# Splitting the up weights of six experts between groups of scatters, in a windowed-attention and top-1 mixture-of-experts kernel

## The chip, the cores and the metric

The kernel runs on one core of a Trainium2 chip (trn2). The metric is device time in microseconds (us) for one launch, from the first to the last work of that core. It was timed in three runs: 367.22 us median, 366.11 to 367.94. A further execution was profiled.

## What is computed

The input x is 8 batches of 512 tokens with 128 features, all float32. There are two residual blocks.

```python
x = x + attention(layernorm(x))        # 16 heads of 8, each query sees the last 32 keys
h = layernorm(x)
probs = softmax(h @ w_router)          # 8 columns; 7 experts, column 7 is "no expert"
topk_vals, topk_idx = top_k(probs, 2)  # only the first is used
for each token with topk_idx[0] = e < 7:
    out = 2.0 * topk_vals[0] * ((h @ w_up[e]) * silu(h @ w_gate[e])) @ w_down[e]
shared = (h @ ws_up * silu(h @ ws_gate)) @ ws_down
x = x + out + shared                   # hidden size 512
```

## The kernel before

**Sizes.** The 4096 tokens are NT = 32 tiles of P = 128 rows. A batch b has TPB = 4 tiles, B = 8. E = 8 weight sets are seven experts and the shared one. The tokens sorted by expert fill MT = 38 tiles.

**Stages.** Attention runs until about 150 us of the profiled span. Then the shared hidden layer of batch 0 begins (`shared_up`, `shared_down` on TensorE), and beside it VectorE chooses experts for all tokens and works out at which sorted row each token goes: `find_largest`, `choose_first`, `mark_choices`, `count_choices`, `place_choices`, `place_tokens` (lines 1054 to 1124). The last of them raises `pos_ready`. The shared layer goes on for batches 1 to 7. For each batch and each quarter c of the hidden size TensorE makes two groups of three matmuls (gate: semaphore `g_done`, up: `u_done`), ScalarE takes the silu of the gate (line 790, `silu_done`), VectorE multiplies into hT (line 1030, `h_done`), and TensorE's down matmuls (line 1452) of batch b come behind the first quarter of batch b+1. VectorE adds their result to x (line 1035) and raises `base_done`, once a batch.

**Scatters.** GpSimd sends each token tile to the DRAM tensor `sorted_rows` with one indirect DMA. A row has two halves: the normalised features, and x plus the shared layer's output with gate and token number. The last LATE = 2 batches are sent in halves: their feature half first (8 scatters, line 598), and the other half at the very end. The tiles of batches 0 to 5 are sent whole (24 scatters, line 591), four for a batch, when `base_done` tells that its shared output is in. When all features have landed (`x_scattered`), SyncE loads the first sorted tiles (line 343); when the last halves have landed (`base_scattered`), it loads their base (line 351) and goes on with tile 4. Then the expert tiles run, and each is written out by an indirect DMA (line 623).

**Split weights.** Each weight matrix is needed as a high part (rounded to fp32r) and a low part, whole minus high. `split(n, False)` writes the high part (line 454) and `split(n, True)` waits for it and writes the low part (line 460), both on GpSimd over 128x512 elements. n runs over 2E = 16 matrices: shared gate, shared up, seven gates, seven ups. Those with n below EARLY = 10 are split in the attention stage; the six left are the up weights of experts 1 to 6. TensorE waits for all (`weights_split`, 4E) just ahead of `shared_up(B - 1, NC - 1)`, the last quarter of the shared layer, at about 238 us.

**Order.** Each engine runs its own program in order, and every order is written out by hand; only semaphores tie them. In `low_parts` (line 1020) VectorE makes the low part of xn2T for a batch, and `experts_of_tiles` (lines 1128 to 1134) works out the expert of each sorted tile.

Of the kernel before, what the change touches and what calls it, by code (L numbers as in the profile page):

```python
# [8 lines left out]
def windowed_attention_top1_moe_kernel(  # L9
# [30 lines left out]
    TPB = T // P  # L40
# [7 lines left out]
    E = w_router.shape[1]  # L48
# [20 lines left out]
    with ctx:  # L69
# [11 lines left out]
        def sem(name):  # L81
            return ctx.enter_context(nc.semaphore(name))
# [156 lines left out]
        rows_by_pool, rows_by_act, rows_by_dve = sem("rows_by_pool"), sem("rows_by_act"), sem("rows_by_dve")  # L239
# [127 lines left out]
        def _(pool):  # L367
# [84 lines left out]
            def split_high(e, hi, whole, done):  # L452
                w = slice(e * HID, (e + 1) * HID)
                pool.tensor_copy(hi[:, w], whole[:, w]).then_inc(done, 1)

            def split_low(e, hi, whole, lo, done):
                w = slice(e * HID, (e + 1) * HID)
                split_done[0] += 2
                pool.wait_ge(done, split_done[0] - 1)
                pool.tensor_tensor(lo[:, w], whole[:, w], hi[:, w].bitcast(f32), ALU.subtract).then_inc(done, 1)  # L460

            def split(n, low):

                e = (SHARED, SHARED, *range(NE), *range(NE))[n]
                is_gate = n == 0 or 2 <= n < 2 + NE
                if e == SHARED:
                    pool.wait_ge(shared_in[1 if is_gate else 0], 16)
                else:
                    pool.wait_ge(experts_in[1 if is_gate else 0], 16)
                hi, whole, lo = (gate_hi, gate_flat, gate_lo) if is_gate else (up_hi, up_flat, up_lo)  # L470
                if low:
                    split_low(e, hi, whole, lo, weights_split)
                else:
                    split_high(e, hi, whole, weights_split)
# [68 lines left out]
            EARLY = 5 * PPB  # L543
# [30 lines left out]
            def last_deviations(lo, hi):  # L574

                t = slice(G2 + lo, G2 + hi)
                pool.wait_ge(aggregated, hi)
                then(pool.tensor_scalar(ln_ve[:, t], last_mv[:, lo:hi, 1], 1.0, EPS, ALU.mult, ALU.add))
                pool.tensor_tensor(
                    rstd[:, t], ln_ve[:, t], power[:, 0:1].to_broadcast([P, hi - lo]), ALU.pow  # L580
                ).then_inc(last_rstd, 1)

            last_deviations(0, TPP)
            last_deviations(TPP, TPB)
            pool.wait_ge(rows_by_dve, 1)
            for n in range(EARLY, 2 * E):
                split(n, False)
                split(n, True)

            def scatter(g):  # L590
                pool.indirect_dma_start(  # L591
                    out=sorted_rows, out_offset=bass.IndirectOffsetOnAxis(pos_u[:, g : g + 1], 0),
                    in_=rows[:, g, :, :].rearrange("p a r -> p (a r)"), in_offset=None,
                ).then_inc(x_scattered, 16)

            def scatter_half(g, half, done):
                n = g - (B - LATE) * TPB
                pool.indirect_dma_start(  # L598
                    out=sorted_halves, out_offset=bass.IndirectOffsetOnAxis(half_pos_u[:, half, n : n + 1], 0),
                    in_=rows[:, g, half, :], in_offset=None,  # L600
                ).then_inc(done, 16)

            pool.wait_ge(pads_written, 16 * -(-MT // PADS))
            pool.wait_ge(gates_ready, 1)
            pool.wait_ge(pos_ready, 1)
            for g in range((B - LATE) * TPB, NT):
                scatter_half(g, 0, x_scattered)
            for g in range(NT):
                if g >= (B - 1) * TPB:
                    pool.wait_ge(base_done, g - (B - 1) * (TPB - 1) + 1)  # L610
                elif g % TPB == 0:
                    pool.wait_ge(base_done, g // TPB + 1)
                if g < (B - LATE) * TPB:
                    scatter(g)
                else:
                    scatter_half(g, 1, base_scattered)

# [619 lines left out]
        def _(pe):  # L1237
# [284 lines left out]
            def weights_of(i):  # L1522

                _, starts = nc.values_load_multi_w_load_instructions(
                    tile_at[0:1, i : i + 1], engines=[mybir.EngineType.PE], min_val=0, max_val=(NE - 1) * HID
                )
                return list(starts)
# [90 lines left out]
```

## Time and profile before

| | us |
|---|---|
| median of three runs | 367.22 (366.11 to 367.94) |
| the profiled execution's own time | 365.01 |
| its span, first to last instruction | 363.3 |
| TensorE matmul busy in the span | 316.8 (87%) |
| TensorE weight load busy | 254.6 (70%) |
| VectorE busy | 217.5 (60%) |
| GpSimd busy | 173.4 (48%) |
| ScalarE busy | 155.2 (43%) |

PE is TensorE's matmul, PEld its weight load, DVE VectorE, ACT ScalarE, POOL GpSimd, SPq SyncE's DMA queue. All times below are from the start of the profiled span. Ends of matmuls are modelled, spans of POOL are rough. Where a wait was ended by a semaphore update to which the trace has no instruction that had just ended, the releaser is called "remote"; "issue" means that no such update is known.

### The profile page before, as it was taken

The page shows a single profiled execution, that of the slowest core. Times are in us where ns is not written, and L with a number is a line of the kernel's source. Part 1 is how long each engine was busy: PE and PEld are TensorE (multiplying, and loading weights), DVE is VectorE, ACT ScalarE, POOL GpSimd, SP SyncE. Part 2 cuts the span into 40 slices and gives each one's busy share as a digit, 9 for nine tenths or more (in the row PEclk, how much of TensorE's full clock was granted, in tenths as well). Part 3 has the DMA queues.
Part 4 walks back from the last instruction along what each step waited for, and adds up shares of the span by engine and source line. Part 5 has one row for each costly group of instructions (what it writes and reads, how often), then busy time and mean ns, then how long its engine had stood idle before and what let it go on. Part 6 is the DMA issues. An engine that isn't in the chain of part 4 may idle for free. (4 is left out here: it accounts for less than half of the span.)

```text
span 363.3 us, 12430 instructions
## 1 busy us (share of the span) xinstructions
PE 316.8 (87%) x4978; PEld 254.6 (70%) x4978; DVE 217.5 (60%) x468; ACT 155.2 (43%) x273; POOL 173.4 (48%) x240
## 2 busy tenths in 40 slices
PE   8769898898969898898696799998899999999970
PEld 8646575675637566597684688876788888888860
DVE  6875597887939788589562133343555455555530
ACT  4654353464425575465141122233555555555520
POOL 6542455644537834677377344452433333333331
PEclk9989899999989999999999899999999999999996
DMA  8961222122122211398012111132344333433310
GB/s 216 336 234 51 56 63 62 46 63 54 57 58 57 63 48 48 131 393 252 16 60 105 60 60 61 63 64 60 61 77 81 74 66 69 78 70 74 65 24 0
DMA packets 54457, 32.50 MB, mean 89 GB/s; under 512 B 27376, under 2 KB 48628, under 8 KB 54402
## 3 DMA queue, kind: packets, MB, share of 16 engines
q1 hardware_dynamic: 50832, 25.02, 26.6%
q0 software_dynamic: 2880, 6.43, 5.1%
q8 instruction: 41, 0.67, 0.8%
q10 hardware_dynamic: 690, 0.26, 0.4%
q14 instruction: 14, 0.11, 0.1%
HBM read 13.72 MB, written 11.95 MB: 71 GB/s over the span
## 5 line engine op out<-in xcount | busy, mean ns | idle before, releaser
L623 POOL DMA_INDIRECT out<-y,xn_base x38 | 37.4, 984 | 69.7 <-DVE y L1225 69.7
L1030 DVE TENSOR_TENSOR hT<-psS,PT 128x512 f32<-128x512 f32 x32 | 22.1, 691 | 39.7 <-PE psO L1452 26.5
L1214 DVE TENSOR_TENSOR Pr<-psS,PT 128x512 f32<-128x512 f32 x38 | 26.3, 693 | 29.9 <-issue 20.0
L1559 PE MATMUL psB<-down_sb,Pr 128*128 x304 | 40.4, 276 | 4.2 <-DVE y L1225 3.5
L790 ACT ACTIVATE PT<-psS 128x512 f32<-128x512 f32 x32 | 19.1, 598 | 56.0 <-PE psS L1440 27.8
L1559 PEld LDWEIGHTS psB<-down_sb,Pr 128*128 128x128 f32 x304 | 36.9, 192 | 4.8 <-issue 4.8
L904 DVE TENSOR_REDUCE row_max<-psS 128x16 fp32r<-128x1024 f32 x32 | 37.5, 1212 | 4.5 <-PE psS L1288 4.5
L1319 PEld LDWEIGHTS psO<-VD,PT 128*32 128x32 f32 x2048 | 22.2, 111 | 22.6 <-issue 17.3
L936 DVE STREAM_TRANSPOSE PT<-Pr 128x1024 f32<-128x1024 f32 x32 | 37.4, 1205 | 0.8 <-ACT Pr L710 0.8
L446 POOL TENSOR_TENSOR rows<-rows,proj 128x256 f32<-128x256 f32 x15 | 11.0, 735 | 53.2 <-ACT proj L716 53.1
L710 ACT ACTIVATE Pr<-psS 128x1024 f32<-128x1024 f32 x32 | 32.8, 1024 | 7.8 <-PE psS L1300 7.8
L1319 PE MATMUL psO<-VD,PT 128*32 128x36 f32 x2048 | 26.1, 202 | 9.5 <-DMA VD<-V 5.7
L832 ACT ACTIVATE PT<-psS 128x512 f32<-128x512 f32 x38 | 22.8, 600 | 27.1 <-PE psS L1539 26.3
L591 POOL DMA_INDIRECT sorted_rows<-rows,pos_u x24 | 23.1, 962 | 21.2 <-DVE rows L1035 14.8
L1452 PE MATMUL psO<-down_sb,hT 128*128 128x128 f32 x224 | 28.1, 286 | 4.4 <-DVE hT L1030 4.4
L1452 PEld LDWEIGHTS psO<-down_sb,hT 128*128 128x128 f32 x224 | 27.6, 201 | 5.7 <-DVE hT L1030 5.3
L835 ACT COPY Pr<-psO 128x512 f32<-128x512 f32 x38 | 22.3, 586 | 21.2 <-issue 16.0
L1300 PE MATMUL psS<-row_max,minus_ident 128*128 128x512 f32 x64 | 25.1, 474 | 3.1 <-DVE row_max L904 3.1
L1288 PE MATMUL psS<-Kx,Qx 32*32 32x256 f32 x1024 | 26.0, 401 | 0.0
L598 POOL DMA_INDIRECT sorted_rows<-rows,half_pos_u x16 | 16.9, 1056 | 16.2 <-DVE pos_u L1124 6.4
L1225 DVE SCALAR_TENSOR_TENSOR y<-psB,xn_base 128x128 f32<-128x128 f32 x38 | 13.3, 349 | 18.2 <-PE psB L1559 18.2
L1551 PE MATMUL psO<-ident,Pr 128*128 128x128 f32 x152 | 22.7, 272 | 0.0
(203 smaller groups left out, 681.4 us busy)
## 6 DMA issues: line engine op xcount, KB each, us to landing
sorted_rows<-pad_rows SPq DMA_DIRECT2D x9, 528.0 KB, 5.9
VD<-V SPq DMA_DIRECT2D x120, 36.0 KB, 2.3
xn_base<-sorted_rows SPq DMA_DIRECT2D x38, 66.0 KB
xs<-sorted_rows SPq DMA_DIRECT2D x152, 16.0 KB
rows<-in_L_attn_x SPq DMA_DIRECT2D x8, 256.0 KB, 5.8
gate_sb<-in_L_ffn_w_gate SPq DMA_DIRECT2D x1, 1792.0 KB, 10.5
up_sb<-in_L_ffn_w_up SPq DMA_DIRECT2D x1, 1792.0 KB, 13.9
Kx<-K SPq DMA_DIRECT2D x28, 64.0 KB, 2.4
```

What stands on the lines that cost most here:

```text
L591: pool.indirect_dma_start(out=sorted_rows, out_offset=bass.IndirectOffsetOnAxis(pos_u[:, g : g + 1], 0), in_=rows[:, g, :, :].rearrange("p ...
L623: pool.indirect_dma_start(out=out_list, out_offset=bass.IndirectOffsetOnAxis(tok_u[:, r, :], 0), in_=y[:, r, :], in_offset=None, bounds_ch ...
L710: nc.scalar.activation(Pr[:, half, :], psS[:, half, :], ACT.Exp, scale=SCALE).then_inc(exp_done, 1)
L832: nc.scalar.activation(sg[:, r % 2, :], psS[:, r % 2, 512:], ACT.Silu).then_inc(esilu_done, 1)
L904: nc.vector.tensor_reduce(row_max[:, half, :], s, AX.X, ALU.max).then_inc(max_done, 1)
L936: nc.vector.transpose(PT[:, half, :], Pr[:, half, :]).then_inc(pt_done, 1)
L1214: nc.vector.tensor_tensor(hs[:, r % 2, :], psS[:, r % 2, 0:512], sg[:, r % 2, :], ALU.mult).then_inc(eh_done, 1)
L1288: last = mm(psG[j * BLK : (j + 1) * BLK, g, t * HPG * KEYS : (t + 1) * HPG * KEYS], Qx[r, b % 2, at : at + BLK], Kx[r, b % 2, :, at : at + ...
L1300: last = mm(psG[:, half * GPH + n, :], minus_ident[:, :], m.unsqueeze(2).to_broadcast([P, HPB, KEYS]), start=False, stop=True, skip_group_ ...
L1319: last = mm(psO[g * BLK : (g + 1) * BLK, t, hh * NJ * VW : (hh + 1) * NJ * VW], PT[:, g // GPH, at : at + BLK], VD[:, half * TPP + t, c, : ...
L1452: last = mm(psO[:, 1, k * D : (k + 1) * D], hT[:, c, k * P : (k + 1) * P], down_sb[:, SHARED, c * D : (c + 1) * D], start=(c == 0), stop=( ...
L1559: last = mm(psB[:, 0:D], hsT[:, r % 2, c * P : (c + 1) * P], down_flat[:, bass.ds(start + c * D, D)], start=(c == 0), stop=(c == NC - 1),)
```

## The change

GpSimd's run of six splits, which stood ahead of the scatters and behind a wait for `rows_by_dve`, is taken out together with that wait. A split (high and low part of one matrix) is put behind every fourth scatter instead, until the six are done: two of them among the eight half scatters, then one behind each of the batches 0 to 3.

```diff
             last_deviations(0, TPP)
             last_deviations(TPP, TPB)
-            pool.wait_ge(rows_by_dve, 1)
-            for n in range(EARLY, 2 * E):
-                split(n, False)
-                split(n, True)
 
...
             pool.wait_ge(pos_ready, 1)
+            splits_left = iter(range(EARLY, 2 * E))
+
+            def split_next():
+                n = next(splits_left, None)
+                if n is not None:
+                    split(n, False)
+                    split(n, True)
+
             for g in range((B - LATE) * TPB, NT):
                 scatter_half(g, 0, x_scattered)
+                if g % TPB == TPB - 1:
+                    split_next()
             for g in range(NT):
                 if g >= (B - 1) * TPB:
                     pool.wait_ge(base_done, g - (B - 1) * (TPB - 1) + 1)
@@
                     pool.wait_ge(base_done, g // TPB + 1)
                 if g < (B - LATE) * TPB:
                     scatter(g)
+                    if g % TPB == TPB - 1:
+                        split_next()
                 else:
                     scatter_half(g, 1, base_scattered)
```

## Rows read from the trace of the kernel before

**Rows 1.** Windows: length, busy us of PE, PEld, DVE, ACT, POOL; PE clock; DMA

```profile
172.00:177.00 5.00, 1.96 (x9) 1.10 (x7) 4.69 (x14) 1.29 (x3) 0.00 (x0) 1.00 0.02 5
...
202.00:205.00 3.00, 2.46 (x11) 2.47 (x12) 0.48 (x1) 0.39 (x1) 1.40 (x2) 0.57 0.27 99
```

**Rows 2.** Groups by line, POOL, 157.4 to 171 us: count | busy, mean ns | idle

```profile
L460 POOL TENSOR_TENSOR up_lo<-up_sb,up_hi 128x512 fp32r<-128x512 f32 x6 | 8.3, 1390 | 0.9
L454 POOL CAST up_hi<-up_sb 128x512 fp32r<-128x512 f32 x6 | 4.3, 723 | 1.0 <-DVE rows L1005 1.0
```

**Rows 3.** Timeline of POOL in attention, one low part: start, length, what

```profile
77.54 1.27 POOL L460 TENSOR_TENSOR gate_lo<-gate_sb,gate_hi 128x512 fp32r<-128x512 f32 x1
```

**Rows 4.** Timeline of DVE, 158 to 184 us: start, length, what

```profile
158.50 1.62 DVE L1020 TENSOR_TENSOR xn2T_lo<-xn2T,xn2T_hi 128x512 fp32r<-128x512 f32 x1
...
165.20 1.41 DVE L1075 TENSOR_SCALAR has_expert<-chosen 128x32 f32<-128x32 f32 x1
...
167.58 0.68 DVE L1030 TENSOR_TENSOR hT<-psS,PT 128x512 f32<-128x512 f32 x1
...
176.82 0.68 DVE L1020 TENSOR_TENSOR xn2T_lo<-xn2T,xn2T_hi 128x512 fp32r<-128x512 f32 x1
...
183.20 0.18 DVE L1134 CAST tile_at<-tile_e 128x38 int32<-128x38 f32 x1
```

**Rows 5.** Timeline of PE, 166 to 218 us, idle time ahead in brackets

```profile
166.01 1.07 PE L1452 MATMUL psO<-down_sb,hT 128*128 128x128 f32 x8
...
176.96 3.84 PE L1452 MATMUL psO<-down_sb,hT 128*128 128x128 f32 x32 [1.82 <-DVE hT L1030]
...
184.06 0.50 PE L1438 MATMUL psS<-xn2T_hi,gate_lo 128*128 128x512 f32 x1 [0.45 <-DVE hT L1030]
...
190.45 0.47 PE L1438 MATMUL psS<-xn2T_hi,gate_lo 128*128 128x512 f32 x1
...
198.85 0.40 PE L1440 MATMUL psS<-xn2T_hi,gate_hi 128*128 128x512 f32 x1
...
202.53 5.40 PE L1452 MATMUL psO<-down_sb,hT 128*128 128x128 f32 x32 [2.59 <-DVE hT L1030]
207.69 0.48 PE L1438 MATMUL psS<-xn2T_hi,gate_lo 128*128 128x512 f32 x1
...
216.87 0.47 PE L1438 MATMUL psS<-xn2T_hi,gate_lo 128*128 128x512 f32 x1
...
217.42 0.40 PE L1440 MATMUL psS<-xn2T_hi,gate_hi 128*128 128x512 f32 x1
```

**Rows 6.** Timeline of ACT: the silu behind two of these gate matmuls

```profile
204.61 0.60 ACT L790 ACTIVATE PT<-psS 128x512 f32<-128x512 f32 x1 [4.35 <-remote]
...
217.85 0.60 ACT L790 ACTIVATE PT<-psS 128x512 f32<-128x512 f32 x1 [4.37 <-PE psS L1440]
```

**Rows 7.** Timeline of POOL, 177 to 233 us: scatters

```profile
177.20 1.42 POOL L598 DMA_INDIRECT sorted_rows<-rows,half_pos_u  x1 [6.41 <-DVE pos_u L1124]
...
202.74 0.96 POOL L591 DMA_INDIRECT sorted_rows<-rows,pos_u  x1 [0.30 <-issue]
209.64 0.96 POOL L591 DMA_INDIRECT sorted_rows<-rows,pos_u  x1 [5.93 <-DVE rows L1035]
...
231.80 0.96 POOL L591 DMA_INDIRECT sorted_rows<-rows,pos_u  x1 [0.30 <-issue]
```

**Rows 8.** Timeline of SyncE's DMA queue: loads of sorted features

```profile
234.24 8.69 SPq L343 DMA_DIRECT2D xs<-sorted_rows  x16
...
251.33 7.55 SPq L343 DMA_DIRECT2D xs<-sorted_rows  x16
```

**Rows 9.** Timeline of DVE: the first, second and fifth sorted tile turned

```profile
238.94 0.30 DVE L1138 STREAM_TRANSPOSE xT<-xs 128x128 f32<-128x128 f32 x1
...
239.82 0.30 DVE L1138 STREAM_TRANSPOSE xT<-xs 128x128 f32<-128x128 f32 x1
...
254.58 0.31 DVE L1138 STREAM_TRANSPOSE xT<-xs 128x128 f32<-128x128 f32 x1 [4.04 <-DMA xs<-sorted_rows]
```

## The prediction

> **What bounds the kernel now.** I read the table of windows first, then the timelines of VectorE, TensorE and GpSimd over the stretch that the change touches (157 to 234 us), then the first loads of sorted tiles. The chain that ended last holds only the final write here, so the bound has to be read stage by stage.
>
> From about 162 to 177 us VectorE sets the pace: in the last 5 us of it TensorE works 1.96 us, VectorE 4.69 [rows 1], and TensorE's down matmuls at 176.96 had waited 1.82 us for VectorE's hT [rows 5]. From 177 us TensorE sets it. A batch of the shared layer takes 216.87 - 207.69 = 9.18 us [rows 5] with no gap in it. One batch is different: from 190.45 to 207.69 us it takes 17.24 us [rows 5], 8.06 more. The reader is to see why in two rows. The gate matmul that begins at 198.85 ends at 199.25 [rows 5], but ScalarE's silu, which waits for its semaphore alone, begins at 204.61 and was released by a "remote" update [rows 6]: the signal is 5.3 us late. In an ordinary batch the gate ends at 217.82 [rows 5] and its silu begins at 217.85 [rows 6]. TensorE, starved by the late signals, then gets a lower clock (mean 0.57 from 202 to 205 us [rows 1], so mostly 1.2 GHz), and its down matmuls take 5.40 us [rows 5] against 3.84 at full clock, 1.6 us of the 8.06.
>
> This stretch coincides with GpSimd's longest train: 20 scatters with nothing between them, from 177.20 to 203.70 us, the last 12 of them whole rows [rows 7]. Afterwards POOL waits 5.93 us for `base_done` [rows 7] and sends four at a time, and no signal is late. Whether the train makes the signals late is the question on which this change turns.
>
> **Part 1: the splits leave the choice of experts.** Six high parts of 723 ns and six low parts of 1390 ns go from 157.5 to 170.8 us [rows 2]. POOL then waits for positions until 177.20 [rows 7], so for GpSimd they were free. They cost VectorE something. `low_parts` took 1.62 us beside them and 0.68 without [rows 4], 0.94 more. The small has_expert operation took 1.41 us [rows 4] for 32 elements a partition, where another small one takes 0.18 [rows 4]: 1.2. With smaller excesses on some others (an estimate: half of these two, 1.1 us) VectorE would have up to 3.3 us less work. But most of this can't be used: VectorE's next product, at 167.58 [rows 4], waits for TensorE's down matmuls of batch 0, which end at 166.01 + 1.07 = 167.08 [rows 5], on an engine that was busy throughout. So the chain moves by at most 167.58 - 167.08 = 0.5 us; less the hand-over (some 0.1) I take 0.4, with bounds 0 and 0.5. From there to `pos_ready` VectorE is busy without a gap and carries it on: first scatter at 176.8.
>
> **Part 2: the splits come in among the scatters.** A low part alone takes 1.27 us [rows 3], a high part at most the 0.72 of rows 2; with the gaps of waits around them I take 2.2 us for a split, bounds 2.0 and 2.6. Six are 13.2 us on POOL's queue. What stands behind each is the next scatter. The slots are behind tiles 27 and 31 (halves), 3, 7, 11 and 15, so the last split is over some 15 us ahead of TensorE's wait for `weights_split`; that cover is never at risk.
>
> If TensorE keeps its old times, these 13.2 us are hidden by POOL's old waits: 5.93 us ahead of batch 3 [rows 7] and, with four scatters in a 9.18 us batch, twice 9.18 - 3 x 1.27 - 0.96 = 4.4 ahead of batches 4 and 5, in all 14.7. The room is 1.5 us, plus the 0.4.
>
> VectorE also meets the first split again. That split begins when four halves are out, about 182.4 us of the old time line, and there VectorE runs `experts_of_tiles` (its last operation takes 0.18 at 183.20 [rows 4]) and then `low_parts`. TensorE waited 0.45 us at 184.06 for a product behind these operations [rows 5], so a delay there is paid in full. Its bounds: 0, and 1.2 as for has_expert above. I take 0.4, since only one split stands there now. The products and residuals of later batches read PSUM and one SBUF tile; such operations kept 0.68 us beside the splits (167.58 [rows 4]), so I cost the other five splits at nothing for VectorE. The first and second part cancel: 0.4 - 0.4 = 0.
>
> The measured 1.62 against 0.68 us agrees with a rule of the Trainium skill, SBUF — State Buffer (Two physically separate sides): the port pair that VectorE and GpSimd share is locked for a whole instruction, also when a VectorE operation has two SBUF inputs. By that rule a single collision could hold the small operations at 183 us for a whole low part, which is the upper bound above, and the sum would then be 0.8 us worse.
>
> **Part 3: the long train is cut.** Now there are never more than four scatters in a row, with 2.2 us of pause. If that cures the late signals, TensorE is up to 8.06 us earlier from batch 3 on, but POOL is not. Its 20 scatters up to the slot after 202.74 took 204.01 - 177.20 = 26.8 us; 12 more at 1.27 are 15.2; with the splits and a start at 176.8 the last whole scatter ends at 176.8 + 26.8 + 15.2 + 13.2 - 0.3 = 231.7 us, against 231.80 + 0.96 = 232.76 [rows 7]: 1.1 us earlier, no more. The features of all sorted tiles hang on it. A load takes from its first issue to its use 254.58 - 251.33 = 3.25 us when the use waits for it [rows 8, 9]. The first load began at 234.24 [rows 8], so the first tile could have been used at 237.5, and was at 238.94 [rows 9]: 1.4 us of room. For the second tile, 4 of 16 issues of 8.69 us, that is 2.2 us, later [rows 8], the room at its turn (239.82 [rows 9]) is only some 0.2 to 0.6. VectorE's last product of the shared layer stands behind this second turn, and on it hang the base sums, the last eight scatters, the base loads and then tile 4, for which everything waited at 254.58 [rows 9]. So the gain is capped at 1.1 + 0.4 = 1.5 us, bounds 0.7 and 2.3 (split 2.2 give or take 0.1, the 0.4 of the room). What stops the rest of the 8 us is then POOL: the transfer of the last features becomes late where TensorE was.
>
> Beyond it there is a cost: a TensorE that is through with its shared layer near 231 us would sit idle for some 5 us until the first tile comes. In the trace of before the fall to the lower clock cost 1.6 us after such a stretch; that could take the whole cap back. I take it as not paid at the point and keep it for the range: already half a cure (4 us) reaches the cap with little idle time.
>
> **Sum.** 0 for parts 1 and 2, minus 1.5 for part 3. The profiled execution's 365.01 us becomes 363.5; it was 2.2 below the median of the runs, so against the median 367.22 I forecast 365.7.
>
> **The rivals.** *The train of scatters is not the cause, or pauses of 2.2 us don't cure it.* For it: DMA engines are lightly used there (share 0.27 [rows 1]). Then 0, from -0.4 to +1.2: 366.8 to 368.4. A rule of the Trainium skill, SBUF — State Buffer (Practical consequences), says that a DMA never contends with a compute engine. By it the transfers could not hold up TensorE, and this rival would be the outcome; a late semaphore is, however, not a late operand, so no row here decides it.
>
> *Slower: late signals with every group that comes soon behind another.* The groups of four that were harmless had more than 4 us of pause ahead; the new ones have 2.2 until POOL has caught up with TensorE, at about batch 4. Then not one batch but two run at up to 17.24 us. A full second one would be 8 us; POOL meets `base_done` sooner when TensorE is late, which brings the long pauses back, so I take half: +4, 371.2 us. It decides if signals are late already in the groups of batches 1 to 3.
>
> *Faster than the cap.* The first scatters stretch beside VectorE's `low_parts` (1.42 us against 0.96 [rows 7], three such among eight), 1.4 us in all; should they and the two gaps around each split be shorter than I took, the last features come up to 1.5 us sooner: -3, 364.2 us.
>
> *The change does not do what it says.* The list has six splits and eight slots, so all are made, two within the half scatters; I give this nothing.
>
> **How the numbers follow.** The capped gain (-1.5) has 0.42; no cure 0.20; slower by late signals 0.22; beyond the cap 0.16. A measurement of this kernel tells about 0.5%, 1.84 us, from no change. Of the capped case a third lies beyond that: faster 0.14 + 0.16 = 0.30; same 0.28 + 0.17 = 0.45; slower 0.22 + 0.03 = 0.25. The range goes from 363.6, a little under the case beyond the cap, to 371.0, nearly the price of the slower one. The likeliest case's own range is 364.9 to 366.9.
>
> **What would show each step.** The profile after should show `low_parts` at 158 us at 0.7 us and has_expert near 0.2, VectorE idle for the first time ahead of the product at about 167.2, the first scatter near 176.8, and the splits in the four-scatter gaps at about 2.2 us each. Part 3 is right if no silu waits for a "remote" release between 190 and 205 us, POOL has no wait for `base_done` ahead of batches 3 to 5, and the last whole scatter ends near 231.7. It is wrong if batch intervals above 10 us remain, or if there is more than one of them. A first split that hits `experts_of_tiles` would show as a gap of TensorE of over 0.45 us near 184.

## The result, and the profile after

| | before | changed |
|---|---|---|
| median (range) us | 366.2 (362.55 to 368.38), 10 runs | 361.76 (359.63 to 363.49), 10 runs |
| profiled execution's own time, us | 365.01 | 358.81 |
| its span, us | 363.3 | 357.1 |

The ratio is 0.9893, with a 95% interval from 0.985 to 0.9936: the kernel became faster by 1.1% (0.6% to 1.5%), 2.3 to 5.5 us, about 3.9. (Ratios, here and below, leave out the executions more than 1.5% slower than their kernel's fastest, so they differ a little from the quotient of the medians.) The forecast was 365.7 us with a range of 363.6 to 371.0, a gain of 1.5 us. The time came out below the whole range. The forecast was counted from 367.22 us, the median of three runs; the median of the ten is 366.2. That is 1.0 us of the miss; the larger part is the gain itself, 3.9 us instead of 1.5.

The two profiled executions differ by 6.2 us, and about half of that isn't the change's. VectorE's last normalisation before the changed stretch begins at 156.36 us before and at 153.22 after, so the attention stage alone was 3.14 us shorter. In the trace of before TensorE has a stretch at a granted clock of 0.51 (half, 1.2 GHz) from 103.4 to 106.9 us, which the trace of after lacks. That is from one execution to another, as nothing is changed there: in another execution of the changed kernel (experiment 7) the same normalisation begins at 157.25 us, 4 us later. Below, a **net** difference is one with these 3.14 us taken off.

**The choice of experts.** VectorE's timeline after (start, length, what, idle time before). Lines above 1000 stand 8 lines later than before.

```profile
155.37 0.68 DVE L1028 TENSOR_TENSOR xn2T_lo<-xn2T,xn2T_hi 128x512 fp32r<-128x512 f32 x1
...
161.26 0.40 DVE L1083 TENSOR_SCALAR has_expert<-chosen 128x32 f32<-128x32 f32 x1
...
164.07 0.69 DVE L1038 TENSOR_TENSOR hT<-psS,PT 128x512 f32<-128x512 f32 x1 [1.67 <-PE psO L1460]
...
180.06 0.97 DVE L1136 TENSOR_TENSOR past<-tile_row,rows_end 128x228 f32<-128x228 f32 x1
...
181.48 0.43 DVE L1141 TENSOR_SCALAR tile_e<-tile_e 128x38 f32<-128x38 f32 x1
```

The low part takes 0.68 us where it took 1.62 [rows 4], has_expert 0.40 where it took 1.41 [rows 4]. VectorE has done its work early and waits 1.67 us, until 164.07, for TensorE's down matmuls. At 180.06 it is the other way round: `past` takes 0.97 us beside GpSimd's first split, where it took 0.39 before.

**GpSimd.** Timeline of POOL after: the first group of halves with its split, one later group, the end of the train, and the first of the last eight halves.

```profile
173.50 1.41 POOL L594 DMA_INDIRECT sorted_rows<-rows,half_pos_u  x1 [20.11 <-DVE pos_u L1132]
...
178.70 0.63 POOL L454 CAST up_hi<-up_sb 128x512 fp32r<-128x512 f32 x1
179.48 1.30 POOL L460 TENSOR_TENSOR up_lo<-up_sb,up_hi 128x512 fp32r<-128x512 f32 x1 [0.15 <-POOL up_hi L454]
180.93 1.00 POOL L594 DMA_INDIRECT sorted_rows<-rows,half_pos_u  x1 [0.16 <-issue]
...
188.58 1.00 POOL L587 DMA_INDIRECT sorted_rows<-rows,pos_u  x1 [0.16 <-issue]
...
192.43 0.97 POOL L587 DMA_INDIRECT sorted_rows<-rows,pos_u  x1 [0.30 <-issue]
193.41 0.62 POOL L454 CAST up_hi<-up_sb 128x512 fp32r<-128x512 f32 x1
194.18 1.28 POOL L460 TENSOR_TENSOR up_lo<-up_sb,up_hi 128x512 fp32r<-128x512 f32 x1 [0.15 <-issue]
195.62 1.01 POOL L587 DMA_INDIRECT sorted_rows<-rows,pos_u  x1 [0.16 <-issue]
...
225.67 0.97 POOL L587 DMA_INDIRECT sorted_rows<-rows,pos_u  x1 [0.30 <-issue]
229.81 0.97 POOL L594 DMA_INDIRECT sorted_rows<-rows,half_pos_u  x1 [3.17 <-DVE rows L1043]
```

A split takes a gap's place: from the end of the scatter at 193.40 to the next at 195.62 are 2.22 us, where 0.30 stand without a split, so it adds 1.92. POOL never waits for `base_done` before the end of the whole scatters; it is the last to arrive, as forecast. The second split, beside VectorE's `low_parts`, takes longer: 2.83 us from scatter to scatter.

**TensorE and ScalarE.** The windows of after, columns as in [rows 1], and under them ScalarE's timeline with the first silu behind the down matmuls in each of five batches.

```profile
190.00:205.00 15.00, 15.00 (x87) 12.94 (x86) 6.30 (x10) 4.78 (x8) 12.49 (x13) 1.00 0.22 81
202.00:205.00 3.00, 3.00 (x19) 2.59 (x18) 0.85 (x2) 1.19 (x2) 2.48 (x3) 1.00 0.12 45
```

```profile
190.17 0.60 ACT L798 ACTIVATE PT<-psS 128x512 f32<-128x512 f32 x1 [4.36 <-PE psS L1448]
...
199.37 0.60 ACT L798 ACTIVATE PT<-psS 128x512 f32<-128x512 f32 x1 [4.38 <-issue]
...
208.55 0.60 ACT L798 ACTIVATE PT<-psS 128x512 f32<-128x512 f32 x1 [4.37 <-PE psS L1448]
...
217.95 0.60 ACT L798 ACTIVATE PT<-psS 128x512 f32<-128x512 f32 x1 [4.38 <-PE psS L1448]
...
228.20 0.60 ACT L798 ACTIVATE PT<-psS 128x512 f32<-128x512 f32 x1 [5.43 <-PE psS L1448]
```

TensorE is busy for all 15 us and at full clock, 1.00, where it had 0.57 from 202 to 205 us [rows 1]. The steps from silu to silu are 9.20, 9.18 and 9.40 us: the batch of 17.24 us [rows 5] is gone. The last step is 10.25: about 1 us late again. It lies beside the one train of more than four that the change leaves, eight whole scatters from 216.70 to 226.64 us, behind the last split.

**The sorted tiles.** VectorE's timeline after: the second and the fifth tile turned, and the first base sum.

```profile
233.19 0.31 DVE L1146 STREAM_TRANSPOSE xT<-xs 128x128 f32<-128x128 f32 x1 [0.93 <-DMA xs<-sorted_rows]
...
235.33 0.29 DVE L1210 TENSOR_TENSOR rows<-rows,psO 128x128 f32<-128x128 f32 x1 [1.25 <-issue]
...
247.10 0.31 DVE L1146 STREAM_TRANSPOSE xT<-xs 128x128 f32<-128x128 f32 x1 [2.98 <-DMA xs<-sorted_rows]
```

The second tile now waits for its transfer, at 233.19 against 239.82 [rows 9]: 6.63, net 3.49 us. The fifth is at 247.10 against 254.58 [rows 9]: net 4.34. At the end of the span 3.1 are left. A window of after shows where part of it went back:

```profile
248.80:252.20 3.40, 3.40 (x12) 2.71 (x12) 1.58 (x5) 0.90 (x2) 1.15 (x2) 0.50 0.40 73
```

That is half clock again, behind 2.14 us in which TensorE idled, until the fifth tile was there.

### The profile page after: what moved, and what is told of

It is laid out like the page before. It is cut to its first block and busy times, and to the rows that moved or that the text cites. A ratio compares the mean times of both kernels' runs of the same rounds, so it can differ in the third digit from the quotient of the medians.

```text
span 357.1 us, 12429 instructions
## 1 busy us (share of the span) xinstructions
PE 317.5 (89%) x4978; PEld 256.6 (72%) x4978; DVE 214.9 (60%) x468; ACT 154.4 (43%) x273; POOL 172.1 (48%) x240
## 5 line engine op out<-in xcount | busy, mean ns | idle before, releaser
L594 POOL DMA_INDIRECT sorted_rows<-rows,half_pos_u x16 | 15.9, 995 | 28.4 <-DVE pos_u L1132 20.1
L1308 PE MATMUL psS<-row_max,minus_ident 128*128 128x512 f32 x64 | 24.3, 462 | 2.8 <-DVE row_max L912 2.7
```

The lines of the kernel that those rows point to most:

```text
L1308: last = mm(psG[:, half * GPH + n, :], minus_ident[:, :], m.unsqueeze(2).to_broadcast([P, HPB, KEYS]), start=False, stop=True, skip_group_ ...
```

## The experiments

The theory: a train of scatters with no pause in it makes TensorE's signals late, and pauses prevent that. The rivals: the freed choice of experts brings the gain; the bytes or the kind of the scatters do the harm, not the lack of pauses; or the slow batch comes by chance. Every ratio below is against the kernel before in runs on the same chip.

**1. The kernel before once more**, unchanged, one execution.

> The kernel before, unchanged, profiled once more. If the late signals of TensorE (batch interval 17.2 us instead of 9.2, ScalarE and VectorE released by remote updates) belong to the train of 20 scatters, they stand here again, between the ninth scatter and the last of batch 2, and cost some 8 us. If they were a chance of the one profiled execution, the batch interval is 9.2 to 10 us here.

367.57 us. ScalarE's timeline:

```profile
198.91 0.60 ACT L790 ACTIVATE PT<-psS 128x512 f32<-128x512 f32 x1 [13.18 <-PE psS L1440]
203.13 0.60 ACT L790 ACTIVATE PT<-psS 128x512 f32<-128x512 f32 x1 [3.62 <-remote]
```

The late signals are no accident: they stand in the same batch, and in a worse form: it takes 21.18 us from its first gate matmul to that of the next, 12.0 too many instead of 8.06. TensorE's first gate behind the down matmuls ended at 190.06, and its silu begins at 198.91, 8.9 us late. (The releaser named is the second gate, which happened to end at 198.57.)

**2. Pauses alone.** The kernel before, its splits left in the choice, with three memsets of an otherwise unused tile (2.0 us in all) where the change puts each split.

```diff
+            paused = [0]
+
+            def pause():
+                for _ in range(3 if paused[0] < 18 else 0):
+                    paused[0] += 1
+                    pool.memset(idle[:, :], 0.0).then_inc(idled, 1)
+                    pool.wait_ge(idled, paused[0])
+
...
+                if g % TPB == TPB - 1:
+                    pause()
```

> The kernel before with its six splits still in one run during the choice of experts; GpSimd only fills a small unused tile (three memsets, some 2.1 us) where the changed kernel has its splits, six times. Theory 1 (the uncut train makes TensorE's signals late): late signals vanish, the last whole scatter ends some 3 us sooner after the start of the train than it would if it still waited for base_done, time 0.5 to 1.1% below before, nearly all of the change's gain. Rival (the gain comes from VectorE freed of the splits during the choice): the time is that of before plus 0 to 0.5%, and the late signals stay.

360.37 us, ratio 0.9869 [0.976, 0.9979]. ScalarE's timeline has the first silu behind each batch's down matmuls, the last of them behind the eight-scatter train at the end:

```profile
188.40 0.60 ACT L804 ACTIVATE PT<-psS 128x512 f32<-128x512 f32 x1 [4.37 <-PE psS L1454]
...
197.59 0.60 ACT L804 ACTIVATE PT<-psS 128x512 f32<-128x512 f32 x1 [4.37 <-PE psS L1454]
...
215.96 0.60 ACT L804 ACTIVATE PT<-psS 128x512 f32<-128x512 f32 x1 [4.37 <-PE psS L1454]
...
228.72 0.60 ACT L804 ACTIVATE PT<-psS 128x512 f32<-128x512 f32 x1 [7.60 <-remote]
```

Work that does nothing brings what the change brings: 1.3%, a little more than the 0.5 to 1.1% expected. The splits matter only as pauses.

**3. The choice freed, the train uncut.** The changed kernel, with all six splits in one run behind batch 2.

```diff
             for g in range((B - LATE) * TPB, NT):
                 scatter_half(g, 0, x_scattered)
-                if g % TPB == TPB - 1:
-                    split_next()
...
-                    if g % TPB == TPB - 1:
-                        split_next()
+                    if g == 3 * TPB - 1:
+                        for _ in range(EARLY, 2 * E):
+                            split_next()
```

> The changed kernel with all six splits in one run behind the scatters of batch 2, so the train of 20 scatters is uncut and the choice of experts is free of splits. Theory 1: late signals are back, the batch interval is some 17 us; the six splits (12 us) then stand ahead of batch 3 and are over about when its base is ready; time within 0.3% of before. Rival (the freed choice gives the gain): 0.8 to 1.1% below before.

366.99 us, ratio 1.0089 [1.0006, 1.0173]. The late signals are back in ScalarE's timeline:

```profile
192.41 0.60 ACT L797 ACTIVATE PT<-psS 128x512 f32<-128x512 f32 x1 [4.38 <-remote]
200.43 0.60 ACT L797 ACTIVATE PT<-psS 128x512 f32<-128x512 f32 x1 [7.43 <-remote]
```

The time is 0.9% above before, where within 0.3% was expected. The freed choice by itself gains nothing. With experiment 2 both halves of the change are told apart: the gain belongs to the cuts.

**4. How long must a pause be?** The kernel of experiment 2 with one memset (0.65 us) a pause, in seven places.

```diff
-                for _ in range(3 if paused[0] < 18 else 0):
+                for _ in range(1 if paused[0] < 7 else 0):
```

> The kernel before with the splits in the choice of experts, and behind each group of four scatters up to batch 4 (seven places) one memset of some 0.65 us in place of three (2.0 us at six places). Theory 1a (any cut of the train is enough): no late signals, the last whole scatter is set by TensorE again or ends 6 to 8 us sooner than with long pauses; time 1.2 to 2% below before. Rival 1b (the pause must be long enough for the backlog of the four scatters to drain): late signals are back, batch intervals above 12 us, time within 0.5% of before.

364.42 us, ratio 0.9904 [0.9844, 0.9963]. ScalarE's timeline:

```profile
195.47 0.60 ACT L804 ACTIVATE PT<-psS 128x512 f32<-128x512 f32 x1 [0.81 <-issue]
203.82 0.60 ACT L804 ACTIVATE PT<-psS 128x512 f32<-128x512 f32 x1 [7.75 <-remote]
206.69 0.60 ACT L804 ACTIVATE PT<-psS 128x512 f32<-128x512 f32 x1 [2.27 <-remote]
...
214.91 0.60 ACT L804 ACTIVATE PT<-psS 128x512 f32<-128x512 f32 x1 [3.31 <-PE psS L1454]
```

From 195.47 to 214.91 are 19.44 us for what takes 4.97 + 9.19 = 14.16 undisturbed, so 5.3 are lost, where the train without pauses lost 8.06. The signals become late about a batch later than before: a short pause puts the late signals off and doesn't stop them. The time, 1.0% below before, fits neither expectation (1.2 to 2% below, or within 0.5%). It is about the changed kernel's, though 5.3 us are lost. Of the 8.06 us 2.8 are gained back here, and nothing caps them (the last whole scatter comes 2.3 us earlier); in the changed kernel all are, and GpSimd's queue lets 3.0 us through. The table behind experiment 12 shows this.

**5. Two memsets (1.3 us)** at the same seven places (`2 if paused[0] < 14`), one execution.

> The kernel before with two memsets (1.3 us) behind each group of four scatters, seven places. Theory 1b (a backlog that grows with each scatter and drains in pauses): between the short pauses (onset of late signals after some 13 scatters, 5 us lost) and the long ones (none in groups of four), so late signals begin later or cost under 3 us.

359.75 us. Every batch from 189.59 to 226.33 us takes 9.15 to 9.23 us and no silu has a remote release. So no signal is late in this stretch, which is less than the expectation allowed for. In these executions the pause that suffices behind four scatters lies between 0.65 and 1.3 us.

**6. The last train cut too.** The changed kernel with the split between the two groups of halves moved behind batch 4.

```diff
             for g in range((B - LATE) * TPB, NT):
                 scatter_half(g, 0, x_scattered)
-                if g % TPB == TPB - 1:
+                if g == NT - 1:
                     split_next()
```

> The changed kernel with the split between the two groups of half scatters moved on by one place, so that the splits stand behind the eight halves and behind batches 0 to 4: GpSimd's work is the same, and no train of whole scatters is longer than four. Theory 1: the late signals of the changed kernel at 221 to 228 us (its train of eight whole scatters) vanish too, eight halves in a row do no harm; time 0 to 0.5% below the changed kernel, 1.0 to 1.6% below before. Rival (what counts is the number of scatters in a row, half or whole): late signals of some us in the first train, time 0.5 to 1% below before.

361.21 us, ratio 0.9839 [0.9721, 0.9958]. No silu up to 228 us is late by more than 0.2 us, not even beside the eight halves that now go in one train. But the first tile comes no sooner. VectorE's timeline at this tile, and two lines of TensorE's:

```profile
233.38 0.31 DVE L1146 STREAM_TRANSPOSE xT<-xs 128x128 f32<-128x128 f32 x1 [3.95 <-DMA xs<-sorted_rows]
```

```profile
234.48 0.79 PE L1545 MATMUL psS<-gate_hi,xsT 128*128 x1 [4.38 <-issue]
...
236.19 5.15 PE L1584 MATMUL psO<-down_sb,hT 128*128 128x128 f32 x32
```

Attention took 2.12 us longer in this execution than in that of the changed kernel. Counted from its end, the last whole scatter and the first tile come within 0.2 us of the changed kernel's. TensorE is through with its part sooner and idles 4.38 us; its granted clock is 0.50 from 232.1 to 239.0 us, and the last down matmuls take 5.15 us instead of 3.84.

**7 and 8. The changed kernel and that of experiment 6 again, timed side by side.**

> The changed kernel, unchanged, timed beside the other runs of this call. Theory 1 expects 0.8 to 1.3% below before.

> The kernel with a split behind the eight halves and behind batches 0 to 4 once more, beside the changed kernel. Its shared layer has no late signals, but the last whole scatter ends 2 us later than in the changed kernel, and everything hangs on that. So theory 1 expects it within 0.4% of the changed kernel; if the late signals of the changed kernel near its end cost time of their own, it is 0.5% below it.

The changed kernel: 359.76 us, ratio 0.9813 [0.9751, 0.9874], 1.9% below before where 0.8 to 1.3% was expected. The other: 361.8 us, ratio 0.9892 [0.9846, 0.9938]. The cure of the last late signal gains nothing: the other kernel is 0.6% slower by the medians, where 0.4% either way was expected. POOL's queue sets the end of the whole scatters in both. The freed time of TensorE becomes idle time (4.96 us ahead of the first tile), and behind it the granted clock is about half from 230.1 to 237.0 us, as in experiment 6. That is the cap of the prediction at work, and the cost that it named beside it. In the second execution of the changed kernel the late last silu is there again, with a step of 10.27 us.

**9. Shorten POOL's queue instead.** Two of the six splits go back to the choice; of the four others one stands behind the eight halves and one behind each of the first three groups of six whole scatters.

```diff
             last_deviations(TPP, TPB)
+            pool.wait_ge(rows_by_dve, 1)
+            for n in range(EARLY, EARLY + 2):
+                split(n, False)
+                split(n, True)
...
-            splits_left = iter(range(EARLY, 2 * E))
+            splits_left = iter(range(EARLY + 2, 2 * E))
...
-                if g % TPB == TPB - 1:
+                if g == NT - 1:
                     split_next()
...
-                    if g % TPB == TPB - 1:
+                    if g % 6 == 5:
                         split_next()
```

> Two of the six splits are back in the choice of experts, where VectorE has slack; the other four stand behind the eight halves and behind every sixth whole scatter. GpSimd's train is 4 us shorter. If six whole scatters between pauses of 1.9 us still do no harm, the last whole scatter ends 3 to 4 us sooner and the time is 0.5 to 1% below the changed kernel. If six are too many, late signals come back and it is 0 to 1% above the changed kernel.

357.78 us, ratio 0.977 [0.9717, 0.9823], the lowest median of all. That is 0.55% below the changed kernel in the same set of runs, where 0.5 to 1% was expected. Its interval overlaps that of the changed kernel, so a gain of 2 us over it is likely, not shown. Counted from the end of attention, the last whole scatter ends 2.9 us sooner than in the changed kernel. POOL has caught up with TensorE, as its timeline shows at batch 5, where it waits for `base_done` again:

```profile
221.80 0.96 POOL L591 DMA_INDIRECT sorted_rows<-rows,pos_u  x1 [1.18 <-DVE rows L1047]
```

Trains of six with a pause of 2.2 us between them made no signal late.

**10. Bytes or pauses? A long train of half scatters.** The kernel before with LATE = 8: all 32 tiles are sent in halves, the 32 feature halves first and without a pause. Twelve base halves, of batches 0 to 2 whose sums were already in, follow without a pause too, so the train has 44 half scatters, from 175.82 to 232.5 us. The full result is computed.

```diff
-    LATE = 2
+    LATE = 8
```

> The kernel before with LATE at 8: all 32 tiles are sent in halves, first 32 feature halves in one uncut train, then the other halves as the bases come. GpSimd has 24 scatters (30 us) more and the time is 5 to 15 us longer for it. If the bytes of whole rows (4224 B packets) make the signals late, the 32 halves in a row do no harm: every batch of the shared layer takes 9.2 us during them. If it is the count of scatters in an uncut train, the batches from the tenth scatter on take far more than 9.2 us, over the whole of it.

398.62 us. ScalarE's timeline:

```profile
194.90 0.60 ACT L790 ACTIVATE PT<-psS 128x512 f32<-128x512 f32 x1 [9.25 <-remote]
199.16 0.60 ACT L790 ACTIVATE PT<-psS 128x512 f32<-128x512 f32 x1 [3.66 <-remote]
...
238.71 0.60 ACT L790 ACTIVATE PT<-psS 128x512 f32<-128x512 f32 x1 [22.07 <-remote]
...
249.74 0.60 ACT L790 ACTIVATE PT<-psS 128x512 f32<-128x512 f32 x1 [4.37 <-PE psS L1440]
```

Half the bytes in each scatter, and it is worse. The lateness begins no later than with whole rows: the down matmuls that end 13.5 us into the train are signalled 4.1 us late here (they end at 189.29, VectorE's product that waits for them begins at 193.54 us) and 1.1 us late in the kernel before (190.69 and 191.95), counting 0.13 us for an undisturbed hand-over. A few us behind the end of the train the steps are regular again. The time is 29.6 us above the kernel before in the same set of runs, where 5 to 15 us were expected for the 24 scatters more; the rest came with the late signals.

**11. The same with pauses**, three memsets (1.9 us in all) behind every fourth of the 32 feature halves. The edit is that of experiment 2 and LATE = 8 together, with 24 memsets instead of 18.

> The kernel before with all 32 feature halves sent first, as in the run of the 32-half train (there the train was gapless, the time 398.62 us, and one silu was released 22 us late), but with a pause of three memsets (together about 1.9 us) of a scratch tile behind every fourth half. The full result is computed. Theory (the length of a train without pauses delays TensorE's signals): no remote release later than 1 us, silus 9.2 us apart batch by batch, and a time near or below that of the kernel before, 362 to 368 us, although 32 halves and eight pauses are sent in 32 x 1.27 + 8 x 1.9 = 56 us. Rival (sending halves, or the number of scatters ahead of the base halves, is what costs): a time above 385 us and releases over 5 us late.

398.35 us, ratio 1.0789 [1.0705, 1.0874]. The signals came as the theory had it, the time did not. First ScalarE's timeline, beside the paused train (176.5 to 232 us):

```profile
190.68 0.60 ACT L804 ACTIVATE PT<-psS 128x512 f32<-128x512 f32 x1 [4.37 <-PE psS L1454]
...
199.85 0.60 ACT L804 ACTIVATE PT<-psS 128x512 f32<-128x512 f32 x1 [4.38 <-PE psS L1454]
...
227.38 0.60 ACT L804 ACTIVATE PT<-psS 128x512 f32<-128x512 f32 x1 [4.37 <-PE psS L1454]
```

The first step is 9.17 us, and the three to the last line 9.18 each. Then, behind the last pause, the 32 base halves follow, and they go without one, from 232.59 to 272.7 us. VectorE's timeline beside them:

```profile
248.99 0.29 DVE L1216 TENSOR_TENSOR rows<-rows,psO 128x128 f32<-128x128 f32 x1 [6.12 <-remote]
259.54 0.29 DVE L1216 TENSOR_TENSOR rows<-rows,psO 128x128 f32<-128x128 f32 x1 [10.27 <-remote]
...
267.94 0.69 DVE L1228 TENSOR_TENSOR Pr<-psS,PT 128x512 f32<-128x512 f32 x1 [7.91 <-remote]
...
277.80 0.69 DVE L1228 TENSOR_TENSOR Pr<-psS,PT 128x512 f32<-128x512 f32 x1 [8.24 <-remote]
```

Within one execution the same kind of scatter harms without pauses and not with them. The time missed for another reason. The expectation counted 56 us for the first 32 halves and forgot the other 32, another 40 us on POOL's queue, and the fifth tile has to wait for the end of them. From its first scatter to its last POOL needs 96 us here, where it needed 71 in the kernel before (177.20 to 248.2). That alone is 25 us; pauses in the second train would have made it more.

**12. The kernel of experiment 10, timed without a profile.**

> The same kernel as that of the 32-half train, now timed without a profile too. If the late signals belong to the kernel and not to the act of profiling, the unprofiled runs take 390 to 405 us, 25 to 40 us above the kernel before. If the profiler's own records make TensorE's signals late, they take 362 to 375 us.

The three executions without a profile took 399.73, 404.33 and 405.65 us, a profiled one 407.74; ratio 1.091 [1.0798, 1.1022]. The loss isn't made by the profiling.

**All by one measure.** Attention lasts differently long from execution to execution, so the table counts from the start of VectorE's last normalisation (156.36 us before, 153.22 changed) to the end of the last whole scatter and to the end of the span.

| profiled execution | last whole scatter, us | span's end, us | difference |
|---|---|---|---|
| before | 76.4 | 206.9 | 130.5 |
| 1: before once more | 80.4 | 210.8 | 130.4 |
| 3: train uncut, choice freed | 79.9 | 211.4 | 131.5 |
| 4: pauses of 0.65 us | 74.1 | 204.3 | 130.2 |
| changed | 73.4 | 203.9 | 130.5 |
| 7: changed again | 73.4 | 202.6 | 129.1 |
| 2: pauses of 2.0 us | 73.9 | 203.1 | 129.2 |
| 6: last train cut | 73.3 | 203.4 | 130.1 |
| 8: last train cut, again | 73.8 | 205.7 | 131.9 |
| 5: pauses of 1.3 us | 71.7 | 203.5 | 131.8 |
| 9: four splits among groups of six | 70.5 | 200.9 | 130.4 |

The last whole scatter moves by 9.9 us over these kernels, and what follows it stays within 129.1 to 131.9. So the time hangs on this scatter, as the prediction says. Where late signals remain it comes when TensorE's base sum is in; where they are gone it comes when POOL's queue is through, and in experiment 9 the queue has just caught up.

## Why the prediction was wrong

The mechanism was right, and the likeliest case was the right kind of case: the train is the cause, pauses cure it, and POOL's queue then caps the gain. The size of the cap was wrong, and what came is the rival "faster than the cap" (-3 us), to which I gave 0.16. Its mechanism covers only part of what happened, so that its price of -3 us came so near is in part luck.

**Part 1 held, nearly.** I took 0.4 us, with 0.5 as its upper bound. The product that waits for TensorE moved from 167.58 [rows 4] to 164.07, 3.51, net 0.37 us. The first scatter moved from 177.20 [rows 7] to 173.50, net 0.56, as `count`, which the last split had stretched to 0.37 us, takes 0.16 now. has_expert takes 0.40 us when it is free, not the 0.2 that I expected from an operation on other data, so 1.0 of its 1.41 was the splits' and not 1.2.

**Part 2 held, but it was hidden.** The first split does hit `experts_of_tiles`: `past` takes 0.97 us instead of 0.39, the last small operation but one 0.43 instead of 0.19, and TensorE's gap behind it, at 182.81, is 1.28 us against 0.45 [rows 5], so 0.83 more where I took 0.4 with bounds of 0 and 1.2. The down matmuls at 173.25 took 5.46 us against 3.84 [rows 5], at a granted clock of 0.50 from 173.7 to 177.1 us, 1.6 us that I hadn't in the sum. Neither reached the end: as part 3 says, POOL sets the end of this stretch, and the scatters don't wait for TensorE there.

**Part 3: the failed term is the last whole scatter.** I put its end at 231.7 us, 1.1 earlier than before. It ended at 225.67 + 0.97 = 226.64, net 232.76 - 226.64 - 3.14 = 2.98 earlier. From the first scatter to this end I had 231.7 - 176.8 = 54.9 us; it took 226.64 - 173.50 = 53.14. The 1.8 us between them have two sources. The first is the splits, whose mean was sized 0.2 us too high. A split adds 1.92 us where I took 2.2, since it takes the place of the gap of 0.30 that stands between two scatters anyway: I had its length right (2.2) and counted this gap twice, six times over. One of the six, beside `low_parts`, added 2.53, so the six added 12.1 us and not 13.2. The second is the first scatters, which the rival did name: one of the eight halves was stretched (1.41 us for 0.96) where three had been, 1.0 us less. Slightly longer scatters behind the splits (1.00 for 0.96) take 0.3 back. I also wrote that there are never more than four scatters in a row. There are eight at the end, since POOL has no wait left between batches 4 and 5, and there the signals are about 1 us late again, the interval of 10.25 us that my own sign called wrong. The room of 0.4 us at the second tile was right: net 3.49 there, of which 2.98 are the scatters' (the rest is 0.5).

**What I didn't see.** Up to the first base sum the net gain grows from 3.49 to 242.86 - 235.33 - 3.14 = 4.39 us. From the first of the last down matmuls to that sum are 242.86 - 240.91 = 1.95 us before and 235.33 - 234.14 = 1.19 after, on the same eight matmuls at full clock, so before it the release was 0.8 us late. The prediction counted the late signals of one batch only. At the end 3.1 us are left. The cost that I had named and not charged, a fall of the clock behind an idle TensorE, was paid at 248.8 to 252.2 us: 3.4 us at half clock, from 4.34 net at the fifth tile down to 3.1, so 1.3. Experiment 7 is the counter-check: the same kernel has no such stretch there, stands at 4.33 at the fifth tile and ends at 4.4.

**The rivals.** "Pauses don't cure it" is refuted by experiments 2 and 5. "Late signals with every group that comes soon behind another" is refuted at pauses of 2.2 us, but its mechanism exists: at 0.65 us (experiment 4) and in a train of eight whole scatters behind 2.2 us, signals are late. The rule that I weighed, from the Trainium skill, SBUF — State Buffer (Who interferes with whom, Practical consequences), holds that a DMA never contends with a compute engine. Whether an operand was ever held up no run here shows. But TensorE did lose time beside GpSimd's scatters: its signals were 5.3 us late [rows 5, 6], and in experiment 10 its matmuls came 2.8 us apart. So a reader who takes the rule as "DMA traffic can't slow TensorE" is wrong by the whole of part 3, and the measurement decides.

**The range.** Its lower end stood "a little under" the rival's point of 364.2 us. My bounds of a split (2.0 to 2.6) left out the 1.92 that came five times, though the trace of before had a low part of 1.27 [rows 3] and a gap of 0.30 to subtract. Both parts without any gap, less the gap replaced, are 1.27 + 0.72 - 0.30 = 1.7; this lower bound would have opened the range by 6 x 0.3 = 1.8 us, to 361.8, about the time that came.

## What to carry to other kernels

When GpSimd issues many indirect scatters in a row, look at whether ScalarE or VectorE wait for a "remote" release while TensorE's matmul had ended long before. If so, put work that GpSimd has to do anyway between groups of scatters; 1.3 us behind every four and 2.2 us behind every six were enough here. Keep the work short, as the queue of scatters can become what everything waits for. And when an operation is put into a gap, subtract the gap: what it adds is the new distance less the old one, and a small error is multiplied by the number of places.

## What was not expected of the hardware

**How lateness goes with the pauses:** none in 20 scatters, 8 to 12 us lost; 0.65 us behind every four, 5.3 us lost; 1.3 us, nothing. A train of eight at the end cost 1 us in the changed kernel and 3.6 us in experiment 2 (228.72 - 215.96 is 12.76 instead of 9.18), whereas eight halves at the start cost nothing (experiment 6). Six with 2.2 us of pause cost nothing (experiment 9). In experiment 3 eight whole scatters stand behind 12 us of splits, and there the step is still 9.82 us. So a longer pause ahead of the eight shortens the lateness (3.6 us behind 2.0, 0.6 behind 12) and doesn't remove it; what sets eight whole scatters at the end apart from eight halves at the start, no run tells.

**The transfers themselves don't pile up.** The kept traces have every DMA packet. A whole scatter is 32 packets of 4224 B, a half one 16 of them, and each has 16 more of 4 B. The last of these ends 1.1 us behind GpSimd's instruction (0.9 for a half one) from the first to the last scatter of each train, up to 2.2 us for a few of them, in the kernel before and in experiment 10 alike, also where TensorE's signals are 5 to 22 us late. A backlog of the scatters' own transfers is ruled out by that.

**TensorE itself is slowed, not only its signals.** In experiment 10 its timeline late in the train of 44, at a granted clock of 0.5 from 218.9 us on, is this, inside one group of down matmuls with no wait of the program between them:

```profile
218.13 0.27 PE L1452 MATMUL psO<-down_sb,hT 128*128 128x128 f32 x1 [1.89 <-issue]
220.93 0.37 PE L1452 MATMUL psO<-down_sb,hT 128*128 128x128 f32 x1 [2.53 <-issue]
223.72 0.37 PE L1452 MATMUL psO<-down_sb,hT 128*128 128x128 f32 x1 [2.43 <-issue]
```

One matmul in 2.8 us, where 32 of them take 3.84 us [rows 5] undisturbed (0.12 each). It reads as if TensorE's reports of finished work were let out at a slow rate, heap up, and at last hold up the engine. That is an inference: which path it shares with GpSimd's scatters no run here tells. VectorE's signals come promptly beside the same train: in the trace of before its product ends at 194.69 + 0.69 = 195.38 us and the matmul that waits for it begins at 195.44.
